# Attention with a gated FFN on eight cores: the opening stage rearranged, from the first loads to the first scores

## The chip, the cores and the metric

One Trainium2 chip, all 8 cores, one program per core and no traffic between them. Cores 2b and 2b+1 work on batch b. The metric is the device time of one launch, in microseconds, set by the slowest of the eight cores; lower is better.

## The reference, cut to what matters

The input is x, 4 batches of 1024 rows of 256 numbers. Each row is normalised, and an attention branch and an FFN branch both start from the normalised rows.

```python
xn = (x - mean(x)) / sqrt(var(x) + 1e-5)                       # per row of 256
# attention, 16 heads of 128
q  = rope(rmsnorm(xn @ Wq + bq));  lk = rope(rmsnorm(xn @ Wlk + blk));  lv = xn @ Wlv + blv
w_cmp   = softmax((xn @ Wcmp + bcmp) in blocks of 4 rows)      # one logit per row
entries = weighted sum of each block's 4 rows                  # 256 entries
ck = rope(rmsnorm(entries @ Wk + bk));  cv = entries @ Wv + bv
ctx = 0.5 * (top-8 attention of q over ck, cv  +  attention of q over a window of lk, lv)
s   = ctx @ Wo + bo
# FFN
hidden = silu(xn @ W1.T) * (xn @ W3.T)                         # 1024 wide
g   = silu(hadamard(hidden) @ W2.T)
out = x + s * g
```

## The kernel before

**Work per core.** A core owns 4 tiles of 128 query rows of its batch. It reads all 8 row tiles, since the compressed entries need every row: five of them (numbers 3 to 7) are the rows whose keys and values its queries see, and tiles 0, 1, 2 serve only the entries. The five key tiles are loaded, normalised and turned first; `GROUPS` holds that split. A core whose queries are the later or the earlier half differs only in which of two neighbouring key tiles a query tile is: `keep` and `next` are the identity times 1 or 0, and `query_rows` (L1261) multiplies each query tile with both and adds, in two passes of 128x128 f32 matmuls for 4 tiles and 2 halves of the width.

**Staging.** The program is a straight list per engine. There is an opening stage (L1079 to L1112 for VectorE, L768 to L810 for ScalarE, L1399 to L1427 for TensorE), then a loop of 64 steps, one head of one query tile each, in which scores, top-8, softmax, turning and values of neighbouring steps overlap, and projections and FFN pieces are slotted in. This text is about the opening stage. It ends with `scores(0)`, the first scores.

**What the opening stage does, in order of the data.** SyncE issues every load from one queue. VectorE takes statistics of five tiles (L943, L947), ScalarE forms 1/sqrt(var) as exp(-0.5 ln) (L714, L716), VectorE normalises the five tiles (L952). TensorE turns them into banks `SC[0]`, `SC[1]` and `T` (`key_rows`, L1250), and ScalarE and VectorE split each into a high f16 part and the rest (L722, L959), because every precise product is three f16 matmuls. `query_rows` makes the queries' rows in banks `SC[2]` and `X`, which are split the same way (L727, L964) and kept whole as `xqf` for the FFN (L732). The weights for keys are split by ScalarE (L589) and GpSimd (L447). Then come the key projections `project(0)` and `project(1)`, with biases added by VectorE (L851) and the rotation of RoPE on GpSimd (L459 to L467). Beside it run the logits of the compressed entries: eight dot products on VectorE (L973, `row_logits`), turned by TensorE (`turn_logits`, L1270), softmax over blocks of four (L984 to L998), spread back to rows by TensorE (`weights_by_row`, L1280, matmuls L1284), made block-diagonal (L1003), and 32 small matmuls that form the entries (`entries`, L1293).

**What sets the order.** Each engine executes its list in order and waits on semaphores. On TensorE the opening list is: warm-up matmuls on a constant tile (`keep_warm`, each two instructions at L1397), `key_rows`, `query_rows`, 6 warm-ups, `project(0)`, `project(1)`, 8 warm-ups, `up(0)`, `turn_logits`, `up(1)`, `weights_by_row`, `up(2)`, `entries`, `turn_heads(0)`, `turn_heads(1)` (L1196), `project(2)`, `compressed_rows` (L1302), `up(3)`, `up(4)`, and so on to `scores(0)`. `up(n)` is one piece of FFN-up (L1360); its gate is three ScalarE activations (L680 to L684, `hidden_gate`) and two VectorE products (L1045, L1048, `hidden`).

**Three shared banks.** Projections, turned heads and FFN pieces take the banks `J[0..2]` in turn, by their place in `jobs[START]` (L139): P0, P1, F0, F1, F2, T0, T1, P2, F3, F4, T2, ... A piece waits (`turn_of`, L1321) until the piece three places ahead of it has been read out. So `project(2)` (P2) waits until `hidden(2)` has read F2.

## Time and profile before

| | us |
|---|---|
| median of 3 runs | 327.34 (327.0 to 327.73) |
| the profiled execution, its own time | 327.36 |
| its span, slowest core (core 6) | 325.4 |
| spans of the eight cores | 320.7 to 325.4 |
| TensorE busy | 303.6 (93%) |
| VectorE busy | 236.4 (73%) |
| ScalarE busy | 230.8 (71%) |
| GpSimd busy | 185.7 (57%) |

The span runs from a core's first instruction to its last. The granted clock is the share of full speed that TensorE was given: 1.00 is 2.4 GHz, 0.50 is 1.2 GHz. Idle time of an engine is put beside the instruction that ended it.

### The profile page before, as it was taken

What the parts mean: (1) busy time and instruction counts of PE and PEld (TensorE: products, weight loads), DVE (VectorE), ACT (ScalarE), POOL (GpSimd) and SP (SyncE); (2) the same over time, 40 slices, a digit from 0 to 9 for tenths busy, and PEclk for the clock granted to TensorE, in tenths of its full rate; (3) what the DMA queues carried; (4) which work ended last, traced back from release to release, by engine and by line L of the source; (5) the groups of instructions that cost most, each with busy time, mean ns of one, the idle gap of its engine ahead of it and who ended that gap; (6) DMA issues with size and microseconds to landing.
All of it is one profiled execution on the core that took longest, in us unless ns stands there. A gap on an engine that the chain in (4) does not pass through costs nothing.

```text
span 325.4 us, 6892 instructions; the slowest of 8 cores (320.7 to 325.4 us)
## 1 busy us (share of the span) xinstructions
PE 303.6 (93%) x2142; PEld 245.2 (75%) x2142; DVE 236.4 (73%) x881; ACT 230.8 (71%) x613; POOL 185.7 (57%) x276
## 2 busy tenths in 40 slices
PE   8299978888999999998999999999999999999986
PEld 8297955657788887786788868577878887988774
DVE  0878456879997869786899898958697668465443
ACT  1243737699898979795888778959797668685660
POOL 2227523978865653646679997856665353431230
PEclk9879999999999999999999999999999999999999
DMA  6996251212300110007100201200000000000000
GB/s 155 294 337 202 69 193 65 64 35 65 94 5 3 25 42 0 5 30 237 57 2 1 67 0 34 71 27 3 3 0 1 2 0 2 2 2 16 2 17 32
DMA packets 6563, 18.43 MB, mean 57 GB/s; under 512 B 608, under 2 KB 2784, under 8 KB 6016
## 3 DMA queue, kind: packets, MB, share of 16 engines
q1 hardware_dynamic: 6528, 18.00, 17.6%
q8 instruction: 17, 0.28, 0.3%
q14 instruction: 18, 0.15, 0.1%
HBM read 17.48 MB, written 0.52 MB: 55 GB/s over the span
## 4 chain that ended last, share of the span: by engine, by line
PE 73%; DVE 12%; ACT 9%; issue 3%; DMA 2%; POOL 0%; DVEq 0%; ACTq 0%; POOLq 0%
PE proj L1159 19%; PE context L1246 13%; PE proj L1390 9%; PE score L1159 8%; PE turn L1228 5%; PE proj L1371 4%; PE proj L1360 4%; PE proj L1196 3%; DMA wof<-x 2%; ACT pt L709 2%; DVE ss L856 1%; PE proj L1335 1%; ACT f_th L682 1%; PE score L1293 1%; DVE nm L921 1%
## 5 line engine op out<-in xcount | busy, mean ns | idle before, releaser
L467 POOL TENSOR_TENSOR y<-rot 128x256 f32<-128x256 f32 x36 | 26.3, 731 | 60.1 <-ACT sq L596 59.4
L709 ACT ACTIVATE pt<-turn 128x512 f32<-128x512 f32 (+1 forms) x61 | 33.0, 540 | 24.1 <-PE turn L1228 24.1
L486 POOL TENSOR_SCALAR prob<-prob,rden 128x256 f32<-128x256 f32 x64 | 30.9, 482 | 30.7 <-DVE rden L938 30.6
L459 POOL TENSOR_TENSOR rot<-y,tabc 128x256 f32<-128x256 f32 x36 | 26.4, 732 | 22.9 <-DVE y L851 14.6
L1246 PE MATMUL context<-pt,vf 128*128 128x128 f32 x252 | 38.4, 275 | 0.0
L654 ACT ACTIVATE prob<-sloc,nm,rq 128x256 f32<-128x256 f32 x64 | 38.1, 595 | 0.0
L905 DVE MAX8 st<-score 128x8 f32<-128x224 f32 (+3 forms) x64 | 22.1, 345 | 17.7 <-PE score L1159 17.7
L1228 PE MATMUL turn<-cs,prob 128*128 128x128 f32 x215 | 33.6, 273 | 0.6 <-ACT pt L709 0.5
L1246 PE MATMUL context<-pt,cvf 128*128 128x128 f32 x190 | 32.2, 279 | 1.2 <-ACT pt L709 1.0
L1246 PEld LDWEIGHTS context<-pt,vf 128*128 128x128 f32 x252 | 33.2, 192 | 0.0
L447 POOL TENSOR_TENSOR wcl<-wst,wch 128x512 f16<-128x512 f32 x24 | 27.8, 1164 | 9.0 <-ACT wch L589 9.0
L1246 PEld LDWEIGHTS context<-pt,cvf 128*128 128x128 f32 x190 | 28.2, 191 | 5.9 <-ACT pt L709 2.7
L1390 PE MATMUL proj<-wof,ctx_f 128*128 128x256 f32 x128 | 30.5, 381 | 1.8 <-DVE ql L872 0.9
L652 ACT ACTIVATE score<-score,nm,rq 128x224 f32<-128x224 f32 (+3 forms) x64 | 29.6, 463 | 1.9 <-DVE nm L921 1.9
L1159 PE MATMUL proj<-wch,xnh 128*128 128x512 f16 x80 | 30.3, 379 | 0.5 <-DVE ql L872 0.5
L1159 PE MATMUL proj<-wcl,xnh 128*128 128x512 f16 x80 | 30.3, 379 | 0.0
L1159 PE MATMUL proj<-wch,xnl 128*128 128x512 f16 x80 | 30.3, 379 | 0.0
L661 ACT ACTIVATE prob<-prob,rden 128x224 f32<-128x224 f32 (+3 forms) x64 | 27.8, 435 | 2.6 <-DVE rden L938 2.5
L1390 PEld LDWEIGHTS proj<-wof,ctx_f 128*128 128x128 f32 x128 | 24.0, 190 | 7.3 <-DVE y L851 1.5
L1228 PEld LDWEIGHTS turn<-cs,prob 128*128 128x128 f32 x215 | 25.4, 141 | 4.0 <-issue 3.8
L596 ACT ACTIVATE sq<-y 128x512 f32<-128x512 f32 x36 | 22.4, 624 | 6.7 <-DVE y L851 6.7
L463 POOL TENSOR_TENSOR rot<-y,tabs 128x256 f32<-128x256 f32 x36 | 26.8, 743 | 0.0
(172 smaller groups left out, 871.5 us busy)
## 6 DMA issues: line engine op xcount, KB each, us to landing
wst<-wqkv SPq DMA_DIRECT2D x12, 512.0 KB, 3.6
qkb_in<-qkb SPq DMA_DIRECT2D x8, 256.0 KB, 3.4
wof<-wo SPq DMA_DIRECT2D x1, 2048.0 KB, 8.0
stage<-w1t SPq DMA_DIRECT2D x1, 1024.0 KB, 15.9
stage<-w3t SPq DMA_DIRECT2D x1, 1024.0 KB, 19.7
stage<-w2t SPq DMA_DIRECT2D x1, 1024.0 KB, 8.2
wof<-x SPq DMA_DIRECT2D x1, 640.0 KB, 7.6
w2f<-tables SPq DMA_DIRECT2D x1, 528.0 KB, 13.9
```

What stands on the lines that cost most here:

```text
L447: pool.tensor_tensor(wcl[:, g % 2, a, k, :], wst[:, a, k, :], wch[:, g % 2, a, k, :], ALU.subtract).then_inc(w_lo[a], 1)
L459: pool.tensor_tensor(rot1[:, :, :], of[:, :, 0:ROT], over_heads(tabc[:, tab, :]), ALU.mult).then_inc(rot_parts, 1)
L463: pool.tensor_tensor(rot2[:, :, :, :], halves[:, :, ::-1, :], turned_tab.broadcast_to([P, HG, 2, HALF]), ALU.mult).then_inc(rot_parts, 1)
L486: pool.tensor_scalar(prob[:, h, C:W], prob[:, h, C:W], rden[:, h, 1:2], 1.0, ALU.mult, ALU.mult).then_inc(p_ready, 1)
L652: act.activation(SC[m % 3][:, 0:ns], SC[m % 3][:, 0:ns], EXP, bias=nm[:, i, 0:1], scale=rq[:, q % QB, h:h + 1])
L654: act.activation(prob[:, h, C:W], sloc[:, i, :], EXP, bias=nm[:, i, 1:2], scale=rq[:, q % QB, h:h + 1], accum_out=den[:, i, 1:2]).then_inc ...
L661: act.activation(prob[:, h, 0:ns], prob[:, h, 0:ns], ACT.Copy, scale=rden[:, h, 0:1]).then_inc(psc_ready, 1)
L709: act.activation(pt[:, i, 0:cols], turned_bank(m)[:, 0:cols], ACT.Copy).then_inc(pt_ready, 1)
L1159: ins = pe.matmul(out_, l, r, start=start and n == 0, stop=stop and n == 2)
L1228: ins = pe.matmul(to[:, n * P:n * P + P], prob[:, h, b * P:b * P + P], ident, start=(n == 0), stop=(n == len(blocks) - 1), is_transpose=True)
L1246: ins = pe.matmul(to[:, h * P:h * P + P], v, pt[:, i, cols], start=(n == 0), stop=(n == len(jobs) - 1))
L1390: ins = pe.matmul(bank_[:, 0:HID], ctx_f[:, q % 2, h, :], wof[:, q // QT * HG + h, :], start=(h == 0), stop=(h == HG - 1))
```

## The change

- **Loads.** The row tiles 3 to 7 and the identity go first, and SyncE then waits until the rows have landed (`sp.wait_ge(x_in[0], 16)`) before it issues anything else. `keep` and `next` are columns of one number per partition now, so that first load of constants shrinks from 416 to 162 columns. The FFN-up weights come in two halves by columns: the first half of both where the whole was, the second half after the masks; `small` is cut so that the vector of logit weights comes ahead.
- **Normalising.** VectorE computes -mean/sqrt(var) (`row_shifts`) and normalises tiles 3, 4, 5; ScalarE normalises tiles 6, 7 and later 0, 1, 2 (`normalise_rows(n)` on ScalarE).
- **Queries' rows.** `query_rows` is gone. ScalarE copies the turned key rows times `keep` (`queries_kept`), VectorE adds the turned rows one tile on times `next` (`queries_next`, two instructions for each half of the width), ScalarE makes the f16 part from that (`queries_high`), and VectorE the rest (`queries_low`), now from SBUF and no longer from PSUM. That also frees bank `X` earlier.
- **TensorE's order.** 20 warm-ups in place of 22, then 4 more once the rows are there, 3 after the statistics, 3 after the factors. `key_rows` goes tile by tile. `turn_logits` stands ahead of `up(0)`, `weights_by_row` ahead of `up(1)`, and `entries` ahead of `up(2)`.
- **VectorE's and ScalarE's order.** See the diff.

```diff
             load_rows(0)
             sp.dma_start(cs[:, 0:had], consts[:, 0:had]).then_inc(consts_in, 16)
+            sp.wait_ge(x_in[0], 16)
             load_weights(0, 1)
             load_rows(1)
-            sp.dma_start(sml[:, 0:late], small[:, 0:late]).then_inc(small_in, 16)
+            sp.dma_start(sml[:, 0:logit], small[:, 0:logit]).then_inc(wcmp_in, 16)
             load_bias(0, 1)
+            sp.dma_start(sml[:, logit:late], small[:, logit:late]).then_inc(small_in, 16)
             sp.dma_start(scrap("tables"), tables).then_inc(tables_in, 16)
-            for n, src in enumerate((w1t, w3t)):
-                sp.dma_start(stg[n][:, :], src).then_inc(stage_in[n], 16)
+            load_up(0)
...
             sp.dma_start(mask_words[:, :], masks).then_inc(masks_in, 16)
+            load_up(1)
...
+            def normalise_rows(n):
+                act.wait_ge(ln_shift, n + 1)
+                for t in BY_ACT[n]:
+                    act.activation(xrow[:, t, :], xrow[:, t, :], ACT.Identity, bias=lnn[:, t:t + 1],
+                                   scale=lnr[:, t:t + 1]).then_inc(xa_rows, 1)
+            def queries_kept(k):
+                act.wait_ge(xtl_done, k + 1)
+                act.activation(xqf[:, k, :], SC[k][:, :], ACT.Copy, scale=cst("keep")).then_inc(xqk_done, 1)
...
             norm_factors(0)
+            normalise_rows(0)
             for k in range(KC):
                 weights_high(0, 1, k)
             for n in range(KC + 1):
                 rows_high(n)
+            for k in range(KC):
+                queries_kept(k)
             norm_factors(1)
+            normalise_rows(1)
             for k in range(KC):
                 queries_high(k)
-                queries_full(k)
             squares(0)
             squares(1)
+            block_exp()
             factors(0)
-            block_exp()
+            hidden_gate(0)
+            factors(1)
             for k in range(KC):
                 weights_high(0, 0, k)
-            hidden_gate(0)
-            factors(1)
             hidden_gate(1)
+            copy_entries()
             hidden_gate(2)
...
+            def queries_next(k):
+                dve.wait_ge(xqk_done, k + 1)
+                dve.wait_ge(xt_done, KC + 1)
+                body, tail = slice(0, W - P), slice(W - P, W)
+                dve.scalar_tensor_tensor(xqf[:, k, body], SC[k][:, P:W], cst("next"), xqf[:, k, body], ALU.mult,
+                                         ALU.add).then_inc(xqf_done, 1)
+                dve.scalar_tensor_tensor(xqf[:, k, tail], T[:, k * P:k * P + P], cst("next"), xqf[:, k, tail], ALU.mult,
+                                         ALU.add).then_inc(xqf_done, 1)
...
             row_statistics(0)
-            normalise_rows(0)
-            row_statistics(1)
+            row_shifts(0)
+            normalise_rows()
             for n in range(KC + 1):
                 rows_low(n)
-            normalise_rows(1)
-            row_logits(0, 4)
-            queries_low(0)
+            row_statistics(1)
+            for k in range(KC):
+                queries_next(k)
+            row_shifts(1)
+            row_logits(0, 5)
             add_bias(0)
-            queries_low(1)
-            row_logits(4, 5)
+            row_logits(5, NT)
             add_bias(1)
-            row_logits(5, NT)
+            for k in range(KC):
+                queries_low(k)
+            logits_less_maxima()
             sum_squares(0)
-            logits_less_maxima()
+            block_weights()
             sum_squares(1)
-            block_weights()
+            block_diagonal()
             hidden(0)
-            block_diagonal()
...
             keep_warm(WARM, J[2])
+            pe.wait_ge(x_in[0], 16)
+            keep_warm(4, J[2])
+            pe.wait_ge(ln_stats, len(GROUPS[0]))
+            keep_warm(3, J[2])
+            pe.wait_ge(ln_rstd, 1)
+            keep_warm(3, J[2])
             pe.wait_ge(consts_in, 16)
             key_rows()
-            query_rows()
             keep_warm(6, J[2])
             pe.wait_ge(set_done, 3)
             project(0)
             project(1)
             keep_warm(8, J[2])
+            turn_logits()
             up(0)
-            turn_logits()
+            weights_by_row()
             up(1)
-            weights_by_row()
-            up(2)
             entries(range(0, NT // 2))
             entries(range(NT // 2, NT))
+            up(2)
             turn_heads(0)
             turn_heads(1)
```

## Rows read from the trace of the kernel before

**Rows 1.** Spans and granted clocks of single cores.

```profile
core 0: 320.7 us, clock 1.000
core 6: 325.4 us, clock 0.988
```

**Rows 2.** TensorE in order of time, core 6: start us, us, instructions.

```profile
1.09 7.98 PE L1397 MATMUL proj<-ones_f 128*128 128x128 f32 x44 [1.09 <-POOL ones_f L540]
...
23.63 0.38 PE L1159 MATMUL proj<-wch,xnh 128*128 128x512 f16 x1
...
32.50 1.02 PE L1284 MATMUL context<-wof 32*128 32x8 f32 x8
33.45 1.99 PE L1360 MATMUL proj<-xqf,stage 128*128 128x256 f32 x8
35.28 3.65 PE L1293 MATMUL score<-wof 128*128 128x32 f32 x32
38.77 1.07 PE L1196 MATMUL proj<-cs,y 128*128 128x128 f32 x8
39.68 0.38 PE L1159 MATMUL proj<-wch,xqh 128*128 128x512 f16 x1
...
53.50 0.19 PE L1213 MATMUL score<-mask_words 128*128 128x64 bf16 x1
```

**Rows 3.** The same view of core 0.

```profile
11.87 1.06 PE L1255 MATMUL score<-cs,wof 128*128 128x128 f32 x8 [2.65 <-DVE wof L952]
...
47.77 0.19 PE L1213 MATMUL score<-mask_words 128*128 128x64 bf16 x1
```

**Rows 4.** The critical chain of core 6, its first long piece.

```profile
0.74 7.58 DMA wof<-x
```

**Rows 5.** DMA issues of core 0: KB each, us from issue to landing.

```profile
wof<-x SPq DMA_DIRECT2D x1, 640.0 KB, 4.6
```

**Rows 6.** VectorE in order of time, core 0.

```profile
5.41 1.73 DVE L943 BATCH_NORM_STATS2 lns<-wof 128x6 f32<-128x256 f32 x5 [5.41 <-DMA wof<-x]
...
8.35 3.38 DVE L952 TENSOR_SCALAR wof<-wof,lnm,lnr 128x256 f32<-128x256 f32 x5 [0.61 <-ACT lnr L716]
...
17.95 0.68 DVE L964 TENSOR_TENSOR xql<-score,xqh 128x512 f16<-128x512 f32 x1
...
22.19 0.94 DVE L973 CUSTOM_DVE_ANT_0 wof<-wof,sml 128x256 f32<-128x256 f32 x1
```

**Rows 7.** VectorE in order of time, core 7.

```profile
8.46 1.70 DVE L952 TENSOR_SCALAR wof<-wof,lnm,lnr 128x256 f32<-128x256 f32 x5 [0.61 <-ACT lnr L716]
...
16.52 0.42 DVE L973 CUSTOM_DVE_ANT_0 wof<-wof,sml 128x256 f32<-128x256 f32 x1
...
16.86 1.35 DVE L973 CUSTOM_DVE_ANT_0 wof<-wof,sml 128x256 f32<-128x256 f32 x1
```

**Rows 8.** GpSimd in order of time, core 7: building the rotation tables.

```profile
16.78 1.15 POOL L532 TENSOR_TENSOR tabc<-w2f,sml 128x448 f32<-128x448 f32 x1 [4.06 <-DMA w2f<-tables]
```

**Rows 9.** GpSimd in order of time, core 0: splitting the keys' weights.

```profile
9.16 2.42 POOL L447 TENSOR_TENSOR wcl<-wst,wch 128x512 f16<-128x512 f32 x2 [6.33 <-ACT wch L589]
```

**Rows 10.** ScalarE in order of time, core 7: splitting the keys' weights.

```profile
9.72 1.15 ACT L589 ACTIVATE wch<-wst 128x512 f16<-128x512 f32 x2 [1.29 <-DMA wst<-wqkv]
```

**Rows 11.** DMA issues of the page, core 6: weight loads, most of them alone.

```profile
wst<-wqkv SPq DMA_DIRECT2D x12, 512.0 KB, 3.6
```

**Rows 12.** TensorE in order of time, core 7: the first FFN piece.

```profile
23.07 3.32 PE L1360 MATMUL proj<-xqf,stage 128*128 128x256 f32 x8 [2.19 <-issue]
```

**Rows 13.** VectorE in order of time, core 6.

```profile
30.52 0.24 DVE L984 TENSOR_SCALAR wof<-context,sml 32x32 f32<-32x32 f32 x1 [0.15 <-PE context L1276]
...
37.34 0.42 DVE L1048 TENSOR_TENSOR hid<-f_a,proj 128x256 f32<-128x256 f32 x1
```

**Rows 14.** DMA issues of core 6: the rotation tables.

```profile
w2f<-tables SPq DMA_DIRECT2D x1, 528.0 KB, 13.9
```

**Rows 15.** A stretch of core 7: busy us by engine, granted clock, DMA share, GB/s.

```profile
24.00:26.00 2.00, 2.00 (x6) 1.35 (x4) 1.50 (x5) 0.43 (x2) 1.92 (x3) 0.50 1.00 303
```

More of the change, by code:

```diff
@@ L68, in layout @@
     return out, at
[L71 removed]
+SM, SM_COLS = layout((("wcmp", HID), ("bcmp", 1), ("kw", D), ("qw", D), ("kws", ROT), ("qws", ROT), ("bk", D),
                       ("wkv", KC * 2 * D), ("bv", D), ("bo", HID), ("bvt", NH), ("qwt", 1), ("kwt", 1)))
[L73 removed]
+CS, CS_COLS = layout((("ident", P), ("keep", 1), ("next", 1), ("group", CT), ("had", P), ("natural", C // P * C)))
 BF, BF_COLS = layout((("ident", P), ("mask_l", 2 * 2 * P), ("mask_s", MS[QT])))
@@ L264, in cst @@
             return cs[rows, a:b]
-        ident, keep, following = cst("ident"), cst("keep"), cst("next")
+        ident = cst("ident")
         natural = cst("natural").rearrange("p (e c) -> p e c", e=ET)
@@ L291, in program @@
         w2_in, wo_in, xr_in, o_out = sem("w2_in"), sem("wo_in"), sem("xr_in"), sem("o_out")
-        stage_in = [sem("stage_in%d" % i) for i in range(2)]
+        stage_in = [sem("stage_in%d" % i) for i in range(4)]
         set_done, tabk_ready, tabq_ready = sem("set_done"), sem("tabk_ready"), sem("tabq_ready")
@@ L397, in load_bias, with load_up @@
                 sp.dma_start(qkb_in[:, a, :], qkb[g * P:g * P + P, a * W:a * W + W]).then_inc(b_in[a], 16)
-            late, had = SM["wkv"][0], CS["had"][0]
+            def load_up(side):
+                cols = slice(side * FF // 2, (side + 1) * FF // 2)
+                for n, src in enumerate((w1t, w3t)):
+                    sp.dma_start((w1f, w3f)[n][:, :, cols],
+                                 src.rearrange("p (k f) -> p k f", k=KC)[:, :, cols]).then_inc(stage_in[2 * side + n], 16)
+            late, had, logit = SM["wkv"][0], CS["had"][0], SM["kw"][0]
             load_rows(0)
             sp.dma_start(cs[:, 0:had], consts[:, 0:had]).then_inc(consts_in, 16)
+            sp.wait_ge(x_in[0], 16)
             load_weights(0, 1)
             load_rows(1)
-            sp.dma_start(sml[:, 0:late], small[:, 0:late]).then_inc(small_in, 16)
+            sp.dma_start(sml[:, 0:logit], small[:, 0:logit]).then_inc(wcmp_in, 16)
             load_bias(0, 1)
+            sp.dma_start(sml[:, logit:late], small[:, logit:late]).then_inc(small_in, 16)
             sp.dma_start(scrap("tables"), tables).then_inc(tables_in, 16)
-            for n, src in enumerate((w1t, w3t)):
-                sp.dma_start(stg[n][:, :], src).then_inc(stage_in[n], 16)
+            load_up(0)
             sp.dma_start(c_spread, spread).then_inc(spread_in, 16)
@@ L1250, in key_rows @@
             def key_rows():
-                pe.wait_ge(xn_rows, len(GROUPS[0]))
-                for k in range(KC):
-                    for r in range(W // P):
+                for r in range(W // P):
+                    if r < len(BY_DVE):
+                        pe.wait_ge(xn_rows, r + 1)
+                    else:
+                        pe.wait_ge(xa_rows, r + 1 - len(BY_DVE))
+                    for k in range(KC):
                         ins = pe.transpose(SC[k][:, r * P:r * P + P], xrow[:, KS0 + r, k * P:k * P + P], ident)
-                    ins.then_inc(xt_done, 1)
+                        if r == W // P - 1:
+                            ins.then_inc(xt_done, 1)
+                pe.wait_ge(xa_rows, len(BY_ACT[0]))
                 for k in range(KC):
@@ L1259, in key_rows @@
                 ins.then_inc(xt_done, 1)
-            def query_rows():
-                for k in range(KC):
-                    for p in range(QT):
-                        to = QUERY_BANK[k][:, p * P:p * P + P]
-                        pe.matmul(to, xrow[:, KS0 + p, k * P:k * P + P], keep, start=True, stop=False)
-                        ins = pe.matmul(to, xrow[:, KS0 + p + 1, k * P:k * P + P], following, start=False, stop=True)
-                    ins.then_inc(xqt_done, 1)
             def turn_logits():
                 pe.wait_ge(lg_done, NT)
-                pe.wait_ge(xql_done, KC)
-                pe.wait_ge(xqf_done, KC)
                 for r in range(RATIO):
@@ L1341, in up @@
                 if n == 0:
-                    for staged in stage_in:
+                    for staged in stage_in[0:2]:
                         pe.wait_ge(staged, 16)
-                    pe.wait_ge(xqf_done, KC)
+                    pe.wait_ge(xqf_done, 2 * KC)
                 hcol = slice(j * P, j * P + P)
@@ L1490, in shape_constants @@
     masks = ((bf.view(np.uint32) + 0x8000) >> 16).astype(np.uint16).view(f4)
-    put("keep", part * np.eye(P, dtype=f4))
-    put("next", (1 - part) * np.eye(P, dtype=f4))
+    put("keep", np.full((P, 1), part, f4))
+    put("next", np.full((P, 1), 1 - part, f4))
     put("group", (i // RATIO == e).astype(f4))
```

39 lines of the change are left out of this document (21 added, 18 removed).

## The prediction, made before the changed kernel was run

> **What bounds the kernel now.** I read the cores' spans first. They differ by 4.7 us, core 0 at 320.7 and core 6 at 325.4 [rows 1], although all do the same work, and the slowest sets the time. Then TensorE in order of time, core by core. From the mask matmul of the first scores to the end core 6 takes 325.4 - 53.50 = 271.9 us and core 0 320.7 - 47.77 = 272.9 [rows 1 to 3]; the six others lie at 271.8 to 272.2. So what comes after the first scores costs 272 us wherever they fall, and a core's time is decided in the opening stage. This change touches hardly anything else. The question is when core 6, and then the slowest of the eight, gets to its first scores, 53.50 us now.
>
> The chain of waits begins with the load of the rows, 7.58 us on core 6 [rows 4]; the same load landed after 4.6 us on core 0 [rows 5]. TensorE warms up until 1.09 + 7.98 = 9.07 us, starts `project(0)` at 23.63, `weights_by_row` at 32.50, `turn_heads(0)` at 38.77 and `project(2)` at 39.68 [rows 2]. I follow the changed order from point to point, to three landmarks: `weights_by_row`, `project(2)`, first scores. From `project(2)` to the mask matmul is 53.50 - 39.68 = 13.82 us, and there the change alters nothing.
>
> **Rows and normalising.** The rows go alone with a small piece of constants, so I take core 0's 4.6 us from an issue at 0.74 for every core (bounds: 4.6 and core 6's 7.58 [rows 4, 5]); statistics start at 5.4. From there to the normalising is 8.35 - 5.41 = 2.94 us on core 0 [rows 6], so 8.35; the new shift instruction adds some 0.15 (a VectorE instruction on a few columns, 0.24 in rows 13, overlapped). Five tiles took 3.38 us where GpSimd split weights beside them and 1.70 where it did not, 0.34 each [rows 6, 7]. GpSimd's weights now come later, so three tiles take 1.0 us, and ScalarE's two (no row; from 0.34 as VectorE to 0.68 as slow as VectorE beside GpSimd) lie beside them: all five are ready at 9.5 instead of 14.7 on core 6.
>
> **TensorE's own start.** The warm-ups bound it next. 44 instructions end at 9.07; two pairs fewer at 0.11 each (eight transposes of the same kind start within 0.9 us, rows 3) end at 8.6; the ten new matmuls are twenty instructions, 2.2 us, so `key_rows` starts at 10.9, not at 9.5, and its ten transposes end at 12.0. After that the three high parts and low parts alternate between ScalarE and VectorE: about 0.6 for the first high part and 0.6 + 0.6 + 0.4 of VectorE after it (a 512-wide read of a bank is 0.68, rows 6, overlapping by 0.07), 14.2 us. The keys' weights are issued only at 5.5. Alone such a load lands in 3.6 us [rows 11]; core 7's was awaited until 9.72, 7.9 us from its issue, behind and beside others [rows 10]. I take 10.2; ScalarE's 1.15 and GpSimd's 2.42 with half of ScalarE's before them [rows 9, 10] end at 13.2, a us inside the cover. But ScalarE's list has the weights ahead of the rows: its 1.15 must be over by 12.0, so each us of landing after 10.8 goes into the sum. `project(0)` then starts at 14.2, 9.4 us sooner than on core 6. The 32 two-pass matmuls of `query_rows` are off this path; what replaces them stands on VectorE.
>
> **VectorE's list, now the bound.** From 14.2: statistics of three tiles 1.5 (0.35 each, and the aggregation); `queries_next`, twice 384 and 128 columns, no row of its own, between 1.3 (two 512-wide adds at 0.6) and 2.0, taken 1.5; shift 0.15; to 17.4. Five logits at 0.34 [rows 7]: but GpSimd builds the tables when they land, and then one logit took 1.35 in place of 0.42 [rows 7, 8]. Tables landed 13.9 us after issue on core 6 [rows 14], with some 1.4 MB more ahead of them than they have now; I put them near 16, so one or two logits are caught: 2.7, to 20.1. Bias add 0.6; three logits beside the rotation that this add releases, one at 0.34 and two at 0.87 (0.94 long, rows 6), 2.1: the last logit is done at 22.8, `turn_logits` follows. Bias add 0.6. Then `queries_low`, twice, and here the change turns against itself: it read a bank and took 0.68 [rows 6]; now it reads two SBUF operands, as a logit does, while GpSimd rotates. A logit pays 0.5 for that, so I take 0.6 + 0.5 = 1.1 each, 2.2 (bounds 1.2 and 3.2, by the 1.35). From the start of the logits' softmax to `weights_by_row` it was 32.50 - 30.52 = 1.98 us [rows 2, 13]. Sum: 22.8 + 0.6 + 2.2 + 2.0 = 27.6; say 27.5 against 32.50, **5.0 us gained at this landmark**.
>
> The page SBUF — State Buffer of the Trainium skill (Who interferes with whom) says that a VectorE instruction with two SBUF inputs and a GpSimd one that reads SBUF take turns, the later one blocked for the whole of the other, and that an instruction with at most one SBUF input outside the two-port modes is not held up. By that rule the two `queries_low` wait and the ones of before did not, the same sign as my term; without it the sum would end 1.0 us earlier.
>
> Meanwhile TensorE has the last of its eight warm-ups (sixteen instructions) behind it at 18.6 and waits for the logits until 22.8, over 4 us. On core 7 an idle time of 2.19 us ahead of `up(0)` was followed by a granted clock of 0.50, which is 1.2 GHz, and that piece took 3.32 us instead of 1.99 [rows 2, 12, 15]. I expect this on most cores. `up(0)` then ends at 22.8 + 0.6 + 3.3 = 26.7, still before 27.5: hidden. I charge 0.3 for a clock that comes back during `weights_by_row`. The FFN's half weights must be there by 23.4; with 1.3 MB less ahead of them than the whole had, they are.
>
> **What the new order gives back.** Before, `weights_by_row` was followed by one FFN piece and the entries, 33.45 - 32.50 = 0.95, 35.28 - 33.45 = 1.83, 38.77 - 35.28 = 3.49, heads 0.91: 7.18 us to `project(2)` [rows 2]. After, two FFN pieces stand behind it, and the last, `up(2)`, right ahead of the heads. `project(2)` needs the bank of `up(2)`, so it must wait for the gate and both products: from start of `up(2)` to the end of the second product was 37.34 + 0.42 - 33.45 = 4.31 us [rows 2, 13], hidden under the entries then, bare now. So 0.95 + 1.83 + 3.49 + 4.31 = 10.58 from `weights_by_row` to `project(2)`: **3.4 us given back**, half in the piece moved, half in TensorE's stand for the bank.
>
> **Sum.** First scores at 27.5 + 10.6 + 13.8 + 0.3 = 52.2 against 53.50: 1.3 us. Span 52.2 + 271.9 = 324.1. The profiled execution took 327.36, 1.96 beyond its span, and lies 0.02 from the median of the runs. Forecast **326.0 us**. All cores should come near each other, and core 0 gets slower, from 320.7 to about 324.
>
> **The rivals.** (B) VectorE's list meets GpSimd less: tables land after the logits, `queries_low` at 0.6. That takes off 1.0 + 1.0 + 1.0 of the added terms, 323.0 to 324.6, middle 323.8. For it: core 0's logits ran at 0.34 as long as GpSimd was idle. Against it: the bias add releases GpSimd just ahead of them. (C) The rows don't land sooner on the slow core (7.58 us stays: two neighbours that both start with rows). The weights are then issued at 8.4 and land at 13.1, rows split at 16.5, 2.3 later than above: 328.3. For it: core 6's slow row load had the same start. Against: half the cores had 4.6 us with the other traffic beside it. This is the side of slower; it decides from a row landing at 8.0 us on, and at 7.3 us it is a tie, 327.3. (D) The granted clock falls while TensorE stands for the bank, 1.7 us, and `project(2)` and `compressed_rows`, 3 us at full speed, take 6: 329. Core 7's drop followed 2.19 us, but 2.2 us idle later on brought none. (E) The halved FFN loads or the weights land late; each us past 23.4 or 10.8 costs one, middle 327.
>
> [...]
>
> **How the numbers follow.** A measurement of this kernel can tell about 0.2% from no change: below 326.7 is faster, above 328.0 slower. Chances: forecast 0.54 (own range 325.0 to 327.0), B 0.14, C 0.15, D 0.07, E 0.10. Faster: 0.46 of the forecast, B, and 0.02 of E, 0.62. Slower: 0.09 of C, D, and 0.01 of E, 0.17. The rest, 0.21, is the same. Eight in ten: 323.4 to 328.2.
>
> **What would show it.** Right: statistics at 5.4 us on every core; `project(0)` near 14; TensorE idle before `turn_logits` and the clock at half after it; logits and `queries_low` near 0.9 to 1.2 us while GpSimd works; `weights_by_row` near 27.5; a wait of 1.5 us or more ahead of `project(2)`; 272 us after the first scores. Wrong: rows landing past 7 us, `weights_by_row` before 26 or past 29, no wait for the bank, or a rest other than 272.

## The result and the profile after

The changed kernel takes 332.25 us (median of 4 runs, 329.36 to 334.84) against 327.53 for the kernel before beside it. The ratio is 1.0119, 95% interval 1.0082 to 1.0155: slower, where 326.0 had been forecast. The ratios leave out executions in which one half of the chip's cores (0 to 3 or 4 to 7) was slower than the other at a lower granted clock, and those more than 1.5% above the kernel's fastest, so a median beside one can lie higher than the ratio says.

The page of the profile after, and the spans of its cores:

```profile
span 329.4 us, 6870 instructions; the slowest of 8 cores (324.1 to 329.4 us)
...
PEclk9995799999999999999999999999999999999999
...
core 0: 324.1 us, clock 0.989
core 1: 326.0 us, clock 0.990
core 2: 327.6 us, clock 0.979
core 3: 329.4 us, clock 0.979
...
core 6: 326.7 us, clock 0.979
```

Every core has lost against the kernel before, core 6 (its slowest, 325.4 in [rows 1]) by 1.3 us and core 0 by 3.4, and each core has spent time below full clock. The profiled execution took 331.37 us, 1.97 beyond its span. TensorE in order of time on core 3, the slowest; `L1313` is `turn_logits`, `L1397` an FFN-up piece, `L1321` `weights_by_row`, `L1330` the entries, `L1239` the heads, and the row at 57.39 is the first scores' mask:

```profile
14.58 0.38 PE L1202 MATMUL proj<-wch,xnh 128*128 128x512 f16 x1 [1.55 <-DVE xnl L988]
...
17.16 1.95 PE L1434 MATMUL proj<-ones_f 128*128 128x128 f32 x16
24.03 0.65 PE L1313 MATMUL context<-wof,cs 128*32 128x8 f32 x8 [4.92 <-DVE wof L1014]
25.22 3.75 PE L1397 MATMUL proj<-xqf,stage 128*128 128x256 f32 x8 [0.54 <-issue]
28.90 1.87 PE L1321 MATMUL context<-wof 32*128 32x8 f32 x8
30.70 3.49 PE L1397 MATMUL proj<-xqf,stage 128*128 128x256 f32 x8
34.03 4.00 PE L1330 MATMUL score<-wof 128*128 128x32 f32 x32
37.84 3.33 PE L1397 MATMUL proj<-xqf,stage 128*128 128x256 f32 x8
41.00 1.04 PE L1239 MATMUL proj<-cs,y 128*128 128x128 f32 x8
43.54 0.39 PE L1202 MATMUL proj<-wch,xqh 128*128 128x512 f16 x1 [1.50 <-DVE hid L1089]
...
57.39 0.19 PE L1256 MATMUL score<-mask_words 128*128 128x64 bf16 x1
```

The three landmarks: `weights_by_row` at 28.90 (forecast 27.5), `project(2)` 14.64 us behind it (10.58), first scores 13.85 behind that (13.8), the rest 329.4 - 57.39 = 272.0 (271.9). Early on, the kernel did what the change says: `project(0)` stands at 14.58 where core 6 had 23.63 [rows 2]. The order's 3.4 us are in the forecast; what goes beyond it is for the most part in rows that take 3.3 to 3.8 us where the same piece took 1.99 in [rows 2]. The stretches of core 3 show why; the column behind POOL is the granted clock:

```profile
22.00:24.00 2.00, 0.00 (x0) 0.00 (x0) 2.00 (x7) 0.57 (x1) 1.87 (x3) 0.88 0.95 206
24.00:26.00 2.00, 1.43 (x10) 1.28 (x11) 2.00 (x3) 0.63 (x1) 1.83 (x3) 0.50 0.96 338
...
32.00:34.00 2.00, 2.00 (x6) 1.59 (x6) 0.02 (x1) 0.00 (x0) 2.00 (x2) 0.56 0.85 337
34.00:36.00 2.00, 2.00 (x20) 1.97 (x19) 0.36 (x1) 1.31 (x3) 1.34 (x3) 1.00 0.71 174
36.00:38.00 2.00, 2.00 (x17) 2.00 (x17) 0.48 (x2) 0.00 (x0) 0.00 (x0) 0.79 0.56 225
38.00:40.00 2.00, 2.00 (x6) 1.64 (x6) 0.00 (x0) 0.60 (x1) 0.00 (x0) 0.50 0.00 0
```

The clock fell to 0.50 (1.2 GHz) in the stand for the logits (the idle time of TensorE before them), stayed there for some 10 us, and fell again at the end of the entries, with TensorE shown busy for the whole of the stretches around that second fall. All eight cores have both falls; cores 4 and 6 have a third, at 47 to 52 us. In the kernel before, core 6 has this, at the entries and behind them none, but an early one:

```profile
13.00:15.00 2.00, 0.20 (x1) 0.23 (x2) 2.00 (x5) 0.00 (x0) 1.18 (x2) 0.70 0.96 280
15.00:17.00 2.00, 2.00 (x11) 2.00 (x11) 1.41 (x6) 0.82 (x2) 0.00 (x0) 0.50 1.06 323
...
35.00:37.00 2.00, 2.00 (x20) 1.95 (x18) 0.95 (x3) 1.84 (x6) 2.00 (x3) 1.00 0.00 0
```

Before, no core fell below full clock after 27 us; the falls lay at 10 to 21 us on five of the eight cores (core 7's at 23 to 26 is [rows 15]), two have none. After, none lies ahead of 21 us. The change moved them from the rows' stage to the stage that decides.

VectorE in order of time, core 3 (`L966` statistics, `L995` and `L997` `queries_next`, `L1014` a logit, `L1003` `queries_low`, `L1039` the weights):

```profile
6.44 1.73 DVE L966 BATCH_NORM_STATS2 lns<-wof 128x6 f32<-128x256 f32 x5 [6.44 <-DMA wof<-x]
...
16.32 0.59 DVE L995 SCALAR_TENSOR_TENSOR xqf<-score,cs,xqf 128x384 f32<-128x384 f32 x1
16.82 0.35 DVE L997 SCALAR_TENSOR_TENSOR xqf<-turn,cs,xqf 128x128 f32<-128x128 f32 x1
...
18.96 1.22 DVE L1014 CUSTOM_DVE_ANT_0 wof<-wof,sml 128x256 f32<-128x256 f32 x1
...
23.04 0.93 DVE L1014 CUSTOM_DVE_ANT_0 wof<-wof,sml 128x256 f32<-128x256 f32 x1
...
24.50 1.81 DVE L1003 TENSOR_TENSOR xql<-xqf,xqh 128x512 f16<-128x512 f32 x2
...
27.91 0.18 DVE L1039 TENSOR_TENSOR wof<-wof 32x32 f32<-32x32 f32 x1
```

The weights by row were ready at 28.1, and `weights_by_row` still started only at 28.90, since `up(0)` was in half clock until then. `up(0)` itself started 0.54 late, with nothing awaited but the FFN's half weights. In the DMA issues of core 3 the two halves of `w3t` land 15.2 us after issue in their median (the first is issued near 10.5; if `up(0)` waited for nothing else, it had landed by 25.2):

```profile
stage<-w3t SPq DMA_DIRECT2D x2, 512.0 KB, 15.2
```

### The profile page after: what moved, and what is told of

It reads as the page before. It is cut to its first block, busy times and chain, and to the rows that moved or that the text cites. A ratio compares the mean times of both kernels' runs of the same rounds, so it can differ in the third digit from the quotient of the medians.

```text
span 329.4 us, 6870 instructions; the slowest of 8 cores (324.1 to 329.4 us)
## 1 busy us (share of the span) xinstructions
PE 304.8 (93%) x2126; PEld 244.7 (74%) x2126; DVE 235.0 (71%) x882; ACT 234.7 (71%) x618; POOL 185.5 (56%) x276
## 4 chain that ended last, share of the span: by engine, by line
PE 69%; DVE 11%; ACT 9%; issue 4%; DMA 4%; POOL 0%; SPq 0%; DVEq 0%; ACTq 0%; POOLq 0%
PE proj L1202 18%; PE context L1289 13%; PE proj L1427 9%; PE score L1202 8%; PE turn L1271 5%; PE proj L1397 5%; PE proj L1408 4%; DMA wof<-x 4%; PE proj L1239 3%; ACT pt L722 2%; DVE ss L879 1%; ACT f_th L695 1%; PE score L1330 1%; PE proj L1372 1%; DVE nm L944 1%
## 5 line engine op out<-in xcount | busy, mean ns | idle before, releaser
L472 POOL TENSOR_TENSOR rot<-y,tabc 128x256 f32<-128x256 f32 x36 | 26.6, 740 | 26.3 <-issue 15.0
L476 POOL TENSOR_TENSOR rot<-y,tabs 128x256 f32<-128x256 f32 x36 | 26.9, 747 | 0.0
## 6 DMA issues: line engine op xcount, KB each, us to landing
stage<-w3t SPq DMA_DIRECT2D x2, 512.0 KB, 15.2
```

The lines of the kernel that those rows point to most:

```text
L472: pool.tensor_tensor(rot1[:, :, :], of[:, :, 0:ROT], over_heads(tabc[:, tab, :]), ALU.mult).then_inc(rot_parts, 1)
L476: pool.tensor_tensor(rot2[:, :, :, :], halves[:, :, ::-1, :], turned_tab.broadcast_to([P, HG, 2, HALF]), ALU.mult).then_inc(rot_parts, 1)
```

## The experiments

Four sets, each on one chip with the kernel before beside it, five rounds each. What is said of single cores comes from the one profiled execution of each run. Full-clock durations to keep in mind: an FFN piece 2.0, `weights_by_row` 1.0, heads 1.0.

### Order of TensorE alone, and each fall by itself

**a_order**: the change with TensorE's order of before, and ScalarE's `copy_entries` behind the third gate.

```diff
-            turn_logits()
             up(0)
-            weights_by_row()
+            turn_logits()
             up(1)
-            entries(range(0, NT // 2))
-            entries(range(NT // 2, NT))
+            weights_by_row()
             up(2)
+            entries(range(0, NT // 2))
+            entries(range(NT // 2, NT))
```

> The changed kernel with TensorE's order of before restored: up(0), turn_logits, up(1), weights_by_row, up(2), entries; ScalarE copies the entries after the third gate again. Theory O (the order gives the time back: one FFN piece more behind weights_by_row, and TensorE standing for the bank): weights_by_row to project(2) falls from 14.6 us on core 3 to 7.2, first scores near 50, time near 324. Theory C (half clock after the long wait for logits, and again around the entries, costs most): up(0) fills part of the wait, so the first fall is rarer, the second stays if the entries bring it about; then 7.2 becomes 8 to 9 and the time is 325 to 326. Theory D (late and slow loads are what costs): up(0) waits for its weights until 22 to 25 us, weights_by_row no earlier than 28.5, time 327 or more.

Measured 1.0013 (0.9988 to 1.0038), so 1.1% better than the change, which was measured in another set, and no better than before. From `weights_by_row` to `project(2)` it is 7.2 us on the five cores that kept the clock there. But `up(0)` now waits for the half weights, until 19.3 to 24.2 us, and the logits turn only behind it. Core 0, TensorE in order of time:

```profile
24.25 3.75 PE L1397 MATMUL proj<-xqf,stage 128*128 128x256 f32 x8 [5.54 <-issue]
27.93 0.65 PE L1313 MATMUL context<-wof,cs 128*32 128x8 f32 x8
```

Six of the cores end at 320.2 to 323.0; core 0, with 17 us at half clock in two stretches and a piece of a third, ends at 328.7 and sets the time.

**b_order**: the kernel before with the change's order of TensorE, ScalarE and VectorE behind the projections, nothing else of it. ScalarE's list from `factors(0)` and VectorE's from `sum_squares(0)` stand as the change has them.

```diff
-            up(0)
             turn_logits()
-            up(1)
+            up(0)
             weights_by_row()
-            up(2)
+            up(1)
             entries(range(0, NT // 2))
             entries(range(NT // 2, NT))
+            up(2)
...
```

> The kernel before with only the new order: turn_logits ahead of up(0), weights_by_row ahead of up(1), entries ahead of up(2), and ScalarE's and VectorE's lists of these steps as in the changed kernel. Theory O: weights_by_row no sooner than before (VectorE's list is what it waits for), 3.4 us later at project(2): 330.5 to 331. Theory C: the same and a fall of the clock around the entries on most cores, 1.7 us more: 332. If it costs nothing, the order was not what gave the time back.

Measured 1.0192 (1.0178 to 1.0207): the order alone costs 6 us. On every core `weights_by_row` to `project(2)` is 10.6 to 12.2 in place of 7.2. Of the order's cost 3.4 is the forecast's own term; on the cores without a fall in that stretch it is exactly 10.6. The rest is half clock: on four cores 13.6 us of it in all, 6.8 at 10 to 20 us, much as before, and 6.8 behind.

**a_swap**: the change with only `up(2)` ahead of the entries.

```diff
             up(1)
+            up(2)
             entries(range(0, NT // 2))
             entries(range(NT // 2, NT))
-            up(2)
```

> The changed kernel with one move: up(2) ahead of the entries instead of behind them, and ScalarE's copy of the entries behind the third gate. Theory O: the stand for the bank (1.5 us on core 3) goes, and nothing else: 1.6 us less. Theory C2 (the second fall of the clock comes because a dense FFN piece follows the thin entries): up(2) runs in 1.99 us, no granted clock of 0.50 after 33 us, another 1.5 us less, 3 us in all. If the clock still falls at the end of the entries, the entries themselves bring it about.

Measured 1.0102 (1.005 to 1.0155). The profile shows both things it was to show: the bank is not awaited (heads to `project(2)` 0.9), and the fall at the entries is gone on all eight cores. But the first fall now lasted 10 us on four cores, and there two FFN pieces together took 5.3 to 6.5 us. Core 5:

```profile
23.80 2.94 PE L1397 MATMUL proj<-xqf,stage 128*128 128x256 f32 x8
27.42 1.84 PE L1321 MATMUL context<-wof 32*128 32x8 f32 x8 [0.68 <-DVE wof L1039]
29.19 6.55 PE L1397 MATMUL proj<-xqf,stage 128*128 128x256 f32 x16
```

The profiled execution took 327.65 us, with 325.7 on its slowest core. Four of the five others took 331.4 to 331.9; the mean clock of their slowest core, 0.964, means some 24 us at half clock, and no trace says where. So this order is not enough by itself, and how long the first fall lasts differs between cores and executions.

**a_warm**: the change with 26 warm-ups, not 8, ahead of `turn_logits`.

```diff
-            keep_warm(8, J[2])
+            keep_warm(26, J[2])
             turn_logits()
```

> The changed kernel with 26 warm-ups instead of 8 between project(1) and turn_logits, so that TensorE idles under 1 us there. Theory C: the clock stays at 1.00 there, up(0) takes 2.0 us in place of 3.5 to 3.8, weights_by_row 1.0 in place of up to 1.9; cores 2 and 3, where the low stretch was longest, gain 3 to 4 us, the others 0 to 0.5, since VectorE holds weights_by_row until 26.3 anyway; time 328 to 329, and the spread between cores and runs shrinks. Theory O: no change of the median beyond 0.3%. If the clock falls around the entries nevertheless, that fall is not a consequence of the first one.

Measured 1.017 (1.0123 to 1.0217). The first fall is gone, `up(0)` takes 2.0 on every core, and the time is no better: the fall at the entries or behind them is there on seven of the eight (not on core 0), and on core 5 a stretch at half clock from 27 to 44 us appears. Core 3:

```profile
23.40 1.99 PE L1397 MATMUL proj<-xqf,stage 128*128 128x256 f32 x8
26.89 1.02 PE L1321 MATMUL context<-wof 32*128 32x8 f32 x8 [1.51 <-DVE wof L1039]
...
33.17 3.66 PE L1397 MATMUL proj<-xqf,stage 128*128 128x256 f32 x8
```

### What the second fall hangs on

In [rows 2] the same pieces, entries behind `weights_by_row` and one FFN piece, brought no fall. One difference is left ahead of them: there `weights_by_row` followed `up(1)` after 0.1 us, here TensorE stands 1.5 us.

**a_fill**: a_warm, and nine warm-ups between `up(0)` and `weights_by_row`.

```diff
+            keep_warm(9, SC[0])
             weights_by_row()
             up(1)
```

> The kernel after, with 26 warm-ups ahead of `turn_logits` instead of 8 (as in the run before) and nine more between `up(0)` and `weights_by_row`, in the bank SC[0]. They fill the stand of TensorE for the softmax of the logits, some 2.2 us long with the 26 (from 25.1 to 27.25 on core 0). Theory G (the fall of the granted clock behind the entries comes of that stand: in the kernel before, `weights_by_row` follows `up(1)` after 0.1 us, with the same entries behind it): the fall is gone on most cores, `up(2)` takes 2.0 and not 3.3 to 3.8, `weights_by_row` stays at 26.2 to 27.3, first scores at 50.4 to 51.6, time about 325.5, 1.5% less than with the 26 alone. Theory H (it comes of the entries themselves, 32 columns each, behind too little full work, whatever stands ahead of `weights_by_row`): `up(2)` stays at 3.3 to 3.8 on nearly all cores, first scores at 52 to 53, about 329 to 333.

Measured 1.0074 (1.0045 to 1.0103). The fall at the entries is left on two cores of eight. Core 5, which has none:

```profile
24.11 2.00 PE L1397 MATMUL proj<-xqf,stage 128*128 128x256 f32 x8
25.94 2.17 PE L1434 MATMUL score<-ones_f 128*128 128x128 f32 x18
28.04 1.05 PE L1321 MATMUL context<-wof 32*128 32x8 f32 x8
...
34.34 1.97 PE L1397 MATMUL proj<-xqf,stage 128*128 128x256 f32 x8
```

Without that fall (two have a later one, at 47 to 52 us) `weights_by_row` to `project(2)` is 10.65 us on the six others, where 10.58 had been worked out, and their first scores lie at 51.1 to 52.6 against the forecast's 52.2. The slowest, with 3.4 us at half clock, is at 53.7. The time expected, 325.5, was not reached. In another execution, 329.03 us, the slowest core had a mean clock of 1.000 and still a span of 327.1; it has no trace. So half clock is not all that lies between this kernel and the forecast's span of 324.1, and what the rest is stays open.

**a_dense**: a_warm, and eight warm-ups between `up(1)` and the entries.

```diff
             up(1)
+            keep_warm(8, SC[0])
             entries(range(0, NT // 2))
```

> The kernel after, with the 26 warm-ups, and eight more (sixteen instructions of 128 columns, 1.8 us) between `up(1)` and the entries. The place stands in for the FFN piece that the kernel before has there. Theory H (full-width work right ahead of the entries decides): the fall behind the entries is gone on most cores, `up(2)` at 2.0; the 1.8 us are paid on TensorE's path, so first scores come at 26.8 + 0.95 + 1.85 + 1.8 + 3.5 + 4.3 + 0.9 (bank and heads) + 13.8, about 53, the same as with the fall: about 328. Theory G (the stand ahead of `weights_by_row` decides): the fall stays, first scores at 54 to 55, about 330 or more.

Measured 1.0125 (1.0089 to 1.0161). The fall behind the entries is gone on seven of eight cores, but three have one ahead of them, at 28 to 32 us, and core 2 has one behind as well. The slowest, core 2, ends at 329.6. So filling the stand and putting full-width work right ahead of the entries each take the fall away on most cores: neither theory alone is right. Both leave less of the time ahead of the entries without full-width work; that this is what counts is argued from the three runs, not shown. The one core of a_warm without a fall at the entries stood the shortest ahead of `weights_by_row`, 0.74 us, which speaks for the stand; but in a_noqr, below, three cores fall at 33 to 38 us with no idle time there at all.

### Whether the early gain is real, and what eats it

**a_best**: a_order, with 18 warm-ups ahead of `up(0)` instead of 8.

```diff
-            keep_warm(8, J[2])
+            keep_warm(18, J[2])
             up(0)
```

> TensorE's order of before in the changed kernel (as in the run that restored it), and 18 warm-ups instead of 8 between project(1) and up(0), which cover the 4 to 7 us in which TensorE waited there. Theory C (what is left of the loss is half clock after that wait, on one or two of the eight cores): the clock stays at 1.00 up to the entries, all eight cores reach their first scores at 47 to 50 us, spans 319 to 322, time 321 to 324 against 327.1. If the clock falls at the entries all the same on some core, as on core 0 there, time 325 or more.

Measured 0.992 (0.9899 to 0.994), the lowest ratio of all, but from two executions, 324.3 and 324.7 us. Two others, at 329.2 and 330.3, are left out of it as more than 1.5% above the fastest; their slowest cores had mean clocks of 0.979 and 0.974, some 14 and 17 us at half clock. In the profiled one, 329.2, seven cores reach their first scores at 47.9 to 50.8 us, and core 7, with 13.6 us at half clock, at 54.35:

```profile
31.64 4.20 PE L1330 MATMUL score<-wof 128*128 128x32 f32 x32
...
54.35 0.19 PE L1256 MATMUL score<-mask_words 128*128 128x64 bf16 x1
```

So the clock did not stay up as expected. **a_best2** is the same kernel on another chip, with its neighbours below:

> The kernel after with TensorE's order of before and 18 warm-ups ahead of `up(0)`, once more, beside the three below. Its gain of 0.8% holds: ratio 0.990 to 0.995. Or that ratio was the chip's, and it lies near 0.997 as its neighbour with the queries' rows on TensorE did on another chip.

0.9965 (0.9943 to 0.9988), from eight executions of 324.6 to 326.9 us. Three others, at 330.6 to 331.4, are left out of it, with a mean clock of 0.974 on the slowest core, some 17 us at half clock. So on the two chips ten executions are faster than the kernel before, by 0.8 and 0.35%, and five are nearly as long as the change. With these counted the means are 327.1 and 327.4, and the kernel before beside them has medians of 327.2 and 327.15: no gain of the mean is shown.

**b_warm**: the kernel before with 18 warm-ups instead of 8, to see whether they alone bring that.

```diff
-            keep_warm(8, J[2])
+            keep_warm(18, J[2])
             up(0)
```

> The kernel before, with 18 warm-ups instead of 8 ahead of `up(0)`, nothing else. If the gain of the fastest run is the change's early chain: nothing here (1.000), or slower by up to 0.3% where the ten more warm-ups, 2.2 us, run past the landing of what `up(0)` waits for; on core 6, the slowest, `up(0)` starts 4 us after `project(0)`, so they fit. If the gain is the warm-ups' alone: 0.993 to 0.996. The only core of before whose `up(0)` ran in half clock is core 7, which is not the slowest, so I expect 1.000.

Measured 1.0162 (1.0122 to 1.0201). The expectation misread the trace: the 4.4 us between `project(0)` (23.63 in [rows 2]) and `up(0)` (28.01) on core 6 were not a stand, they are two projections and the eight warm-ups. Ten more are 2.2 us of path. Core 6:

```profile
20.85 4.18 PE L1397 MATMUL proj<-ones_f 128*128 128x128 f32 x36
24.87 1.89 PE L1360 MATMUL proj<-xqf,stage 128*128 128x256 f32 x8
```

With the remaining 3 us go falls of the clock: they appear at 38 to 57 us, on cores 0, 3, 4 and 7, in the order of before, with no stand added. So the warm-ups alone are a loss, and the change's early chain without them is no gain (a_order, 1.0013); which of the two the shorter executions of a_best owe their time to is not shown. And the falls behind the entries are not bound to the change's order.

**b_wait**: the kernel before with the wait of SyncE for the rows.

```diff
             sp.dma_start(cs[:, 0:had], consts[:, 0:had]).then_inc(consts_in, 16)
+            sp.wait_ge(x_in[0], 16)
```

> The kernel before with one line more: SyncE waits until the first row tiles have landed before it issues the keys' weights and all that follows. Theory D (the wait costs the loads behind it more than it gives the rows): rows land at 5.3 to 6.5 us on every core in place of 5.4 to 8.3, but weights, tables and FFN weights land 1.5 to 3 us later, TensorE then waits ahead of up(0) on all cores; time 327 to 330. If rows were what the slow cores lacked, they gain 2 us and the time falls to 325.

Measured 1.0054 (1.003 to 1.0077): a loss by itself. The rows land at 5.3 to 6.8, but what follows them is late: on core 0 `up(0)` starts at 26.9, 4.6 later than in before, and in half clock. **ao_nowait** is a_order without that wait:

```diff
-            sp.wait_ge(x_in[0], 16)
```

> The changed kernel with TensorE's order of before, and without SyncE's wait for the rows. Theory D: the FFN's half weights land 2 to 3 us sooner, up(0) starts at 20 to 21.5 instead of 20 to 24.2, fewer falls of the clock; rows land as late as 8 us on one core of a pair; with normalising and queries' rows as changed the slow core still has its first scores near 49, time 323 to 325, better than with the wait. If the wait earns its keep, the cores with late rows come out 1 to 2 us longer than with it.

1.0031 (0.9997 to 1.0064, from three executions), where the wait had 1.0013 in another set: no difference that can be told. Its rows land at up to 8.0 us on one core of each pair.

**ao_whole**: a_order with the FFN weights loaded whole in the place of the first halves.

```diff
-            load_up(0)
+            for n, src in enumerate((w1t, w3t)):
+                sp.dma_start(stg[n][:, :], src).then_inc(stage_in[n], 16)
...
-            load_up(1)
```

> The changed kernel with TensorE's order of before, and the FFN's weights loaded whole (8 KB runs, 2 MB) where their first halves (2 KB runs, 1 MB) stood. Theory H (the 2 KB runs are what makes the rate fall to 160 to 230 GB/s between 17 and 23 us): the rate stays above 300 GB/s and the whole pair lands no later than 25 us, about where the halves did. If the run length doesn't matter, the second weights land 3 us later than the halves, up(0) starts at 24 to 27 us and the time grows by 2 us or more over the run that restored the order.

1.0111 (1.0064 to 1.0157). `up(0)` starts at 23.1 to 26.3, in half clock. Against a_order, in another set on the same chip, halving is worth 3 us; it was not what made the halves late. **a_ffn** is a_best with the halves issued ahead of the rotation tables:

```diff
+            load_up(0)
             sp.dma_start(scrap("tables"), tables).then_inc(tables_in, 16)
-            load_up(0)
```

> As the first of this set, with the FFN's half weights issued ahead of the rotation tables (0.5 MB). If their landing bounds the slow cores (`up(0)` starts at 22.6 to 24.5 there, and the logits turn only behind it): `up(0)` 1 to 2 us sooner on them, `weights_by_row` at 27 to 28 in place of 29 to 30, ratio 0.3 to 0.6% below the first of this set. The tables land later, so GpSimd meets fewer logits too. Rival: the tables are awaited by the rotation, which then meets the last logits and `queries_low`, or comes so late that `turn_heads(0)` waits: no change, or slower by 0.3%.

0.9972 (0.9947 to 0.9997), the same as a_best2 beside it. In its profile all `up(0)` are at full clock and start by 23.1, three cores end at 317.5 to 318.9. But on core 4 the clock fell at 29 us and again at 36, `up(2)` took 3.1 and the entries 4.2, and it ended at 324.0. The landing is cured and the time did not follow.

**a_top**: a_best with `queries_low` behind `block_diagonal`.

```diff
-            for k in range(KC):
-                queries_low(k)
             logits_less_maxima()
...
             block_diagonal()
+            for k in range(KC):
+                queries_low(k)
             hidden(0)
```

> The kernel after with TensorE's order of before and 18 warm-ups ahead of `up(0)` (the fastest so far, 0.992 of before), and `queries_low` twice behind `block_diagonal` instead of ahead of `logits_less_maxima`. It measures what `queries_low` costs where the change puts it. If its 1.8 us are on the path: `weights_by_row` 1.8 sooner, about 25.0, `project(2)` 7.2 behind it or up to 1 us more, since the gates of the FFN come 1.8 later in VectorE's list; first scores at about 46.5 to 47.5, time about 323. Rival: TensorE's `up(0)`, `turn_logits` and `up(1)` become the bound, or the FFN's half weights that land at 23 to 25 on some cores; then no gain on the slowest core, 324.5. Rival on the other side: the gate of `up(0)` is needed by `project(2)`'s bank and is late by 1.8: 325.5.

0.9982 (0.9956 to 1.0008). From `turn_logits` to `weights_by_row` it is 2.7 to 3.1 us, where a_best2 has 2.7 to 4.2. But on four cores it is 14.9 to 15.3 us from `project(2)` to the first scores, each with a fall of the clock between 31 and 40 us, and core 3, with 6.8 us at half clock, ends at 324.6. No gain on the slowest core: what comes sooner is given back behind it.

**a_noqr** and, on the chip of a_best2, **a_noqr2**: a_best with the queries' rows picked on TensorE as before.

```diff
             key_rows()
+            query_rows()
...
-            for k in range(KC):
-                queries_next(k)
```

> The kernel after with TensorE's order of before and 18 warm-ups, and the queries' rows picked on TensorE as in the kernel before (32 matmuls against two diagonal matrices, 64 KB each in the first piece of constants), read from two banks by ScalarE and by `queries_low`. All else of the change stays. VectorE loses `queries_next` (1.5 us) and its `queries_low` reads one bank and one tile (0.68 each instead of 0.9); TensorE gets some 3.5 us between `key_rows` and `project(0)`, of which about 1.5 lie under the split of the rows. If VectorE's list is the bound and the move of the queries' rows to it was a loss: `weights_by_row` 1.0 to 2.0 sooner than the 26.2 to 27.5 of the run with this order, time about 323. If the move was a gain: `project(0)` at 16 to 17 delays bias add and logits, `weights_by_row` at 27.5 or later, time 325.5 to 326.5.

> The kernel with the queries' rows picked on TensorE as before, TensorE's order of before and 18 warm-ups, once more. If picking them from turned rows, on VectorE, was a gain: ratio 0.3% or more above the first of this set. If it was none: the same within 0.2%.

0.9968 (0.9948 to 0.9988) and 0.9985 (0.9959 to 1.0012). `project(0)` is later by 2 to 2.5 us and VectorE's list shorter by nearly as much: `weights_by_row` comes at 26.5 to 28.0 and 26.5 to 30.4, in a_best2 at 25.5 to 29.5. This part of the change is neither a gain nor a loss that can be told.

## Why the prediction was wrong, point by point

- **Rows.** 5.4 us forecast on every core; 5.4 to 5.6 on four and 6.4 to 6.7 on the four others, core 3 among them. On core 3 that is 1.0 us later than taken. The rival in which the slow core's load stays at 7.58 did not happen.
- **`project(0)`.** 14.2 forecast, 13.3 to 14.8 measured, 14.58 on core 3: of the 1.0 of the rows 0.4 was left.
- **VectorE's list.** Within 0.5 us in each part but one: `queries_next` 1.5 as taken, `queries_low` 1.81 for the pair instead of 2.2, the last three logits 2.1 as taken. The first five logits took 3.3 on core 3 instead of 2.7: the tables landed 9.9 us after their issue at 8.9, near 18.8 and not 16, and two logits ran beside GpSimd at 1.22 and 1.19. The stand before `turn_logits`, over 4 us, was 4.92. In the prediction's terms `queries_low` pays 0.3 us over 0.6 for each of its two, not 0.5. The Trainium skill's rule on two SBUF inputs (SBUF — State Buffer, Who interferes with whom) agrees in sign: 0.90 each here, 0.68 from a bank in [rows 6]. In a_noqr, where they read a bank again, they take 0.68 each, and the same GpSimd instruction of the rotation is shorter beside them. Core 3 of a_noqr, then core 3 of the change:

```profile
22.42 0.68 DVE L994 TENSOR_TENSOR xql<-score,xqh 128x512 f16<-128x512 f32 x1
22.65 0.73 POOL L474 TENSOR_TENSOR rot<-y,tabc 128x256 f32<-128x256 f32 x1 [0.17 <-DVE y L875]
...
24.72 1.04 POOL L472 TENSOR_TENSOR rot<-y,tabc 128x256 f32<-128x256 f32 x1 [0.17 <-DVE y L874]
```

- **FFN's half weights.** "By 23.4 ... they are" was wrong on core 3: `up(0)` had them at 25.2. The queues were no faster than this, last column, from 19 to 22 us:

```profile
19.00:22.00 3.00, 0.11 (x1) 0.00 (x0) 3.00 (x8) 1.75 (x5) 2.01 (x2) 1.00 0.92 171
```

a_order puts its price in the open. In the change it is small, as the logits turn ahead.
- **`weights_by_row`.** 27.5 forecast, 26.3 to 28.9 measured. On core 3 VectorE had the weights ready at 28.1, 0.6 late, and the cover of `up(0)` was gone (half clock, 3.75 instead of 3.3, started at 25.2 instead of 23.4); it held the step up by 0.8.
- **What the new order gives back.** 10.58 forecast. 10.65 on the cores of a_fill that kept their clock, 14.64 on core 3. The 4.06 between lie in four terms at half clock: 0.85 in `weights_by_row`, 1.50 in `up(1)`, 0.32 in the entries, 1.39 in `up(2)` with the gate and the heads. The stand for the bank itself, 1.0 to 1.5 us, is on all cores.
- **The granted clock: the step that failed.** "I charge 0.3 for a clock that comes back during `weights_by_row`." On core 3 the clock cost 4.9 us on the path: 0.8 ahead of `weights_by_row` and 4.06 behind it. It came back by `weights_by_row` or early in it on six cores, on cores 2 and 3 only after 10 us, and a second fall at the end of the entries, on all eight, was in no part of the sum. The rival that had a fall in the stand for the bank named a late fall and 329 us; the place it gave, `project(2)` and `compressed_rows`, is not where it was: in the trace after those run at full clock. That its 329 lies nearer to the measured time than the forecast is luck. The fall in the stand for the logits was expected "on most cores" from core 7 alone. Core 3 of the kernel before had as long an idle time in the same place, with `up(0)` at full clock behind it:

```profile
25.01 1.97 PE L1360 MATMUL proj<-xqf,stage 128*128 128x256 f32 x8 [2.24 <-issue]
```

In the change the stands of 3.3 to 4.9 us brought it on all eight.
- **After the first scores.** 272 forecast, 271.8 to 272.9 measured.

First scores on core 3 are 5.2 us later than forecast: 1.4 at `weights_by_row` and 4.06 behind it, less the 0.3 already charged. With a constant clock core 3 would by these rows have them at 28.1 + 10.65 + 13.85 = 52.6, 0.4 from the forecast; this is worked out, and the execution of a_fill with a clock of 1.000 and a span of 327.1 speaks against taking it for the slowest core of every execution. Shown by runs: the order costs 6 us in the kernel before (b_order), and full-width work in the stand takes most second falls away and goes with a ratio 1% lower (a_fill against a_warm, on two chips). What decides when the clock falls with TensorE busy, and how long it stays, is open: b_warm has such falls in the order of before, and a_best2 has a fall on seven of its eight cores in its profile, on five of them at 31 us or later. Nor is it settled why one core of a_order spent 17 us at half clock while four others had 3.4.

## What to carry to other kernels

Before an order is changed so that TensorE waits for a longer chain, count what TensorE does around the wait, not only the wait: pieces hidden at full clock are on the path at half clock, and a fall that cost nothing ahead of a late load may come back behind it. Give a forecast with new idle time in TensorE a case in which each following piece takes twice as long, on every core, since the slowest of eight sets the time. Filling a stand with warm-ups can pay only where the engine really stands: in the kernel before, the same ten cost 2.2 us of path and more.

## What the runs showed of the hardware

The clock can fall while TensorE is shown busy throughout: on core 3 between 36 and 38 us, in matmuls with 32 columns. Once down, it came back within 4 us on some cores and only after 7 to 17 us on others, with the engine busy at half speed meanwhile. The Trainium skill says of it (TensorE: Matmul & The Clock Gate, What's actually happening) that "the default state is throttled, and activity releases the throttle"; the stretch from 24 to 33 us of core 3 shows an engine at work for nearly all of it and not released.

Holding back the other loads until the rows had landed shortened their load on the slowest core from 7.58 us [rows 4] to this, in the DMA issues of core 3 after:

```profile
wof<-x SPq DMA_DIRECT2D x1, 640.0 KB, 5.7
```

In b_wait, where that wait is all that differs from the kernel before, the statistics start at 5.3 to 6.8 us, in the kernel before at 5.4 to 8.4. In the change they start at 5.4 to 5.6 us on four cores, as on core 0 of before [rows 6], and at 6.4 to 6.7 on the four others: with only the rows and 81 KB in flight, a difference of 1 us between neighbours stays.
